# Order of layer norm, K/V projection and output projection in an attention-plus-adapter kernel on eight cores

### What is the reference?

```python
xn = layernorm(x)                                  # x: 8 x 2048 x 4096, float32
# attention: 32 heads of 128 share one K and one V head
q = xn @ Wq                                        # 4096 x 4096
k, v = split(xn @ Wkv)                             # 4096 x 256
scores = q @ k.T * scale + alibi_bias, causal
attn_out = (softmax(scores) @ v) @ Wo              # Wo: 4096 x 4096
# adapter: 64 experts of rank 8, top 16 by a router
gate = topk_softmax((xn @ Wq_w.T) @ keys.T)        # per token, 64 wide
ffn_out = ((xn @ A_w.T) * gate) @ B_w.T * 2        # bottleneck of 512
out = x + attn_out + ffn_out
```

### Which lines change?

Five things change together.

1. The layer norm of both chunks is done at the start of the chunk; the tiles between heads 16 and 23 and the drain of the Q groups at head 15 are gone.
2. V of tile t-1 is computed after the transposes of tile t, and the first half of K after tile 3. The V weights get a buffer of their own.
3. The output projection goes token tile by token tile: a whole 4096 x 512 slice of Wo lies in half of `xnT`, two slices alternate, each tile accumulates 36 matmuls in one of two banks, and the Wo loads wait for the buffer alone. The residual has two buffers instead of three.
4. The copy of the broadcast reciprocal (`zb_sb`) moves from VectorE to ScalarE.
5. The first loads of the adapter weight in a chunk wait for the last router matmul.

```diff
-        if c == 0:
-            for t in range(NT):
-                emit_ln_tile(tok0, t)
-            dv_xnT_done = p.cur("dv")
-        else:
-            dv_xnT_done = ln1_dv[0]
+        for t in range(NT):
...
+            if t == 0:
+                dv_tile_prev = p.cur("dv")
+                continue
+            if t == 1:
+                p.need("gpsimd", ("wstream_h", 0))
+                g_k = p.op("gpsimd", lambda E: E.dma_start(
+                    out=wkv_view,
...
+                g_v = p.op("gpsimd", lambda E: E.dma_start(
+                    out=wkv_view_v,
...
+            vt = t - 1
+            p.wait("tensor", "dgw1", g_v)
+            p.wait("tensor", "dv", dv_tile_prev)
...
+            for k in range(NK):
+                pe_v = p.op("tensor", lambda E, b=bank, kk=k, tt=vt: E.matmul(
+                    ps_a[b][:, 0:HD], xnT[:, kk, tt * 128:(tt + 1) * 128],
+                    wkv_view_v[:, kk, :],
...
+            p.wait("vector", "pe", pe_v)
+            dv_v = p.op("vector", lambda E, b=bank, tt=vt, t0=tok0: E.tensor_copy(
+                vT[:, t0 + tt * 128: t0 + (tt + 1) * 128], ps_a[b][:, 0:HD]), inc="dv")
+            p.release(("ps_a", bank), "dv", dv_v)
+            if t == 3:
...
+                for k in range(NK):
+                    pe_k = p.op("tensor", lambda E, kk=k: E.matmul(
+                        ps_c[0][:], wkv_view[:, kk, :], xnT[:, kk, 0:512],
...
-        for half in range(2):
+        for half in (1,):
...
-        for t in range(NT):
+        for t in (NT - 1,):
...
         dv_gate = p.cur("dv")
+        p.release(("astream", 0), "pe", p.cur("pe"))
+        p.release(("astream", 1), "pe", p.cur("pe"))
...
-                    if c == 0:
-                        while qpend:
-                            kind_, sp_, fn_ = qpend.pop(0)
-                            fn_()
-                        p.release(("xnT_w",), "pe", qproj_last_pe[0])
-                        p.release(("xnstage",), "pe", p.cur("pe"))
...
-                    p.wait("vector", "pe", pe_bc)
-                    p.need("vector", ("unb", 2))
-                    dv_zb = p.op("vector", lambda E: E.tensor_copy(zb_sb, ps_tf[1][:]),
-                                 inc="dv")
+                    p.wait("scalar", "pe", pe_bc)
+                    p.need("scalar", ("unb", 2))
+                    dv_zb = p.op("scalar", lambda E: E.copy(zb_sb, ps_tf[1][:]),
+                                 inc="ac")
...
-                if c == 0 and 16 <= h <= 23:
-                    ln1_dv[0] = emit_ln_tile(CH, h - 16)
...
-        p.wait("gpsimd", "pe", p.cur("pe"))
-        p.wait("gpsimd", "dv", p.cur("dv"))
-        p.wait("gpsimd", "ac", p.cur("ac"))
...
+            p.need("gpsimd", ("wo", par))
+            for quarter in range(4):
+                g_wo = p.op("gpsimd", lambda E, qq=quarter, pp=par, ff=fsp: E.dma_start(
+                    out=wo_view[pp][:, qq * 8:(qq + 1) * 8, :],
...
             for t in range(NT):
...
+                bank = t % 2
+                p.need("tensor", ("ps_a", bank))
...
+                for k in range(NK):
+                    p.op("tensor", lambda E, b=bank, kk=k, pp=par, tt=t: E.matmul(
+                        ps_a[b][:], QC[:, kk, tt * 128:(tt + 1) * 128], wo_view[pp][:, kk, :],
+                        start=(kk == 0), stop=False))
```

More of the change, by code:

```diff
@@ L138, in build_program @@
     v_zrow = [scratch[0:1, 5568:6080], scratch[0:1, 6080:6592]]
-    v_xrd = [scratch[:, 4096:4608], scratch[:, 4608:5120], scratch[:, 6144:6656]]
+    v_xrd = [scratch[:, 4096:4608], scratch[:, 4608:5120]]
     v_ost = [scratch[:, 5120:5632], scratch[:, 5632:6144]]
@@ L172, in build_program @@
     wkv_view = wstream[:, 0:4096].rearrange("p (k n) -> p k n", n=128)
+    wkv_view_v = wstream[:, 4096:8192].rearrange("p (k n) -> p k n", n=128)
     b_view = [wstream[:, 0:2048].rearrange("p (k n) -> p k n", n=512),
@@ L176, in build_program @@
                astream[:, 4096:8192].rearrange("p (k n) -> p k n", n=512)]
-    wo_slab = [astream[:, 0:4096].rearrange("p (k n) -> p k n", n=512),
-               astream[:, 4096:8192].rearrange("p (k n) -> p k n", n=512)]
+    wo_view = [xnT[:, 0:16, :].rearrange("p k n -> p (k n)").rearrange("p (k n) -> p k n", n=512),
+               xnT[:, 16:32, :].rearrange("p k n -> p (k n)").rearrange("p (k n) -> p k n", n=512)]
     dv_eps = p.op("vector", lambda E: E.memset(c_eps, 1.0e-5), inc="dv")
@@ L256, in build_program @@
-    ln1_dv = [None]
     for c in range(2):
@@ L259, in build_program @@
         if c > 0:
-            for sem in ("dsab", "dsr0", "dsr1", "dsr2", "do0", "do1"):
+            for sem in ("dsab", "dsr0", "dsr1", "do0", "do1"):
                 for eng in ("vector", "scalar", "tensor"):
                     p.wait(eng, sem, p.cur(sem))
-        if c == 0:
-            for t in range(NT):
-                emit_ln_tile(tok0, t)
-            dv_xnT_done = p.cur("dv")
-        else:
-            dv_xnT_done = ln1_dv[0]
[L271 to L274, removed]
+        for t in range(NT):
+            row0 = tok0 + t * 128
+            xsl = 0
+            v_xstage = v_xstage2[xsl]
+            p.need("sync", ("xstage", xsl))
+            p.need("sync", ("xstage_dv", xsl))
+            v = p.op("sync", lambda E, r=row0, xs=v_xstage: E.dma_start(
+                out=xs, in_=dx[r:r + 128, :]), inc="dsx", incby=16)
+            p.wait("vector", "dsx", v)
+            dv_red = p.op("vector", lambda E, xs=v_xstage: E.reduce_sum(
+                c_nsum, xs, axis=AX.X, negate=True), inc="dv")
+            p.release(("xstage_dv", xsl), "dv", dv_red)
+            p.wait("scalar", "dsx", v)
+            p.need("scalar", ("xnstage",))
+            ac_sq = p.op("scalar", lambda E, xs=v_xstage: E.activation(
+                v_xnstage, xs, AF.Square, accum_out=c_sumsq), inc="ac")
+            p.wait("vector", "dv", dv_red)
+            dv_msq = p.op("vector", lambda E: E.scalar_tensor_tensor(
+                c_msq, c_nsum, 1.0 / (float(D) * float(D)), c_nsum, ALU.mult, ALU.mult),
+                inc="dv")
+            p.wait("vector", "ac", ac_sq)
+            p.wait("vector", "dv", dv_msq)
+            dv_var = p.op("vector", lambda E: E.scalar_tensor_tensor(
+                c_var, c_sumsq, 1.0 / float(D), c_msq, ALU.mult, ALU.subtract), inc="dv")
+            p.wait("scalar", "dv", dv_var)
+            p.wait("scalar", "dv", dv_eps)
+            ac_ln = p.op("scalar", lambda E: E.activation(c_t1, c_var, AF.Ln, bias=c_eps),
+                         inc="ac")
+            p.wait("scalar", "ac", ac_ln)
+            ac_rstd = p.op("scalar", lambda E: E.activation(c_rstd, c_t1, AF.Exp, scale=-0.5),
+                           inc="ac")
+            p.wait("vector", "ac", ac_rstd)
+            dv_lb = p.op("vector", lambda E: E.scalar_tensor_tensor(
+                c_lbias, c_nsum, 1.0 / float(D), c_rstd, ALU.mult, ALU.mult), inc="dv")
+            p.wait("scalar", "dv", dv_lb)
+            ac_apply = p.op("scalar", lambda E, xs=v_xstage: E.activation(
+                v_xnstage, xs, AF.Identity, bias=c_lbias, scale=c_rstd), inc="ac")
+            p.release(("xstage", xsl), "ac", ac_apply)
+            p.wait("tensor", "dgp", ld_ident)
+            p.wait("tensor", "ac", ac_apply)
+            last_pe = None
+            for kb in range(8):
+                bank = kb % 2
+                p.need("tensor", ("ps_t", bank))
+                pe_tr = None
+                for j in range(4):
+                    k = kb * 4 + j
+                    pe_tr = p.op("tensor", lambda E, b=bank, jj=j, kk=k: E.transpose(
+                        ps_t[b][:, jj * 128:(jj + 1) * 128],
+                        v_xnstage[:, kk * 128:(kk + 1) * 128], ident[:]), inc="pe")
+                p.wait("vector", "pe", pe_tr)
+                p.need("vector", ("xnT_w",))
+                dv_ev = p.op("vector", lambda E, b=bank, kb_=kb, tt=t: E.tensor_copy(
+                    xnT[:, kb_ * 4:kb_ * 4 + 4, tt * 128:(tt + 1) * 128],
+                    ps_t[b][:, 0:512].rearrange("p (a b) -> p a b", b=128)), inc="dv")
+                p.release(("ps_t", bank), "dv", dv_ev)
+                last_pe = pe_tr
+            p.release(("xnstage",), "pe", last_pe)
+            if t == 0:
[5 more added lines that the diff above has]
+                    out=wkv_view,
+                    in_=dwkv.rearrange("(k p) n -> p k n", p=128)[:, :, 0:HD]),
+                    inc="dgw0", incby=16)
+                p.need("gpsimd", ("wstream_h", 1))
+                g_v = p.op("gpsimd", lambda E: E.dma_start(
+                    out=wkv_view_v,
+                    in_=dwkv.rearrange("(k p) n -> p k n", p=128)[:, :, HD:2 * HD]),
+                    inc="dgw1", incby=16)
+            vt = t - 1
+            p.wait("tensor", "dgw1", g_v)
+            p.wait("tensor", "dv", dv_tile_prev)
+            bank = vt % 2
+            p.need("tensor", ("ps_a", bank))
+            pe_v = None
+            for k in range(NK):
```

(163 more changed lines are left out.)

3 lines of the change are left out of this document (1 added, 2 removed).

### What does the profiler show before the change?

How to read it: one execution, slowest core, us unless ns; L and a number is a source line. 1 busy time by engine, 2 the same in 40 slices (tenths; PEclk the granted TensorE clock), 3 DMA queues, 4 the chain that set the end, 5 groups by cost and what they waited for, 6 DMA issues and landing times.

```text
span 5294.5 us, 42471 instructions; the slowest of 8 cores (5282.0 to 5294.5 us)
## 1 busy us (share of the span) xinstructions
PE 3554.6 (67%) x14836; PEld 1471.1 (28%) x15108; DVE 1287.9 (24%) x2247; ACT 1183.8 (22%) x1884; POOL 167.5 (3%) x175
## 2 busy tenths in 40 slices
PE   1575666666544556999866666666676667769999
PEld 1332222223111102444422222233321212214444
DVE  4211121111455552000011112222323333230000
ACT  4102222220233220000002223334433333320000
POOL 0000000000000000000000000000000000000000
PEclk7787777778666668999988777667788888879999
DMA  5353322223110004666642221221100101016665
GB/s 120 55 73 57 49 43 48 49 49 56 30 48 36 12 0 82 129 130 132 110 64 49 49 49 33 37 46 25 31 12 5 16 0 16 0 26 135 131 126 123
DMA packets 288491, 302.10 MB, mean 57 GB/s; under 512 B 28192, under 2 KB 249376, under 8 KB 282400
## 3 DMA queue, kind: packets, MB, share of 16 engines
q0 software_dynamic: 244800, 165.26, 23.2%
q1 hardware_dynamic: 25056, 100.54, 5.8%
q10 hardware_dynamic: 18432, 33.56, 1.7%
HBM read 429.53 MB, written 33.55 MB: 87 GB/s over the span
## 4 chain that ended last, share of the span: by engine, by line
PE 55%; DVE 15%; DMA 13%; ACT 10%; issue 6%; DVEq 0%; ACTq 0%; POOL 0%; another core or an unknown queue 0%; POOLq 0%; SPq 0%
PE ps_a L447 19%; DMA wstream<-wq 5%; DVE scratch L625 4%; DMA out<-scratch 4%; PE ps_c L574 4%; PE ps_t L579 4%; ACT astream L775 4%; PE ps_a L870 3%; PE ps_c L870 3%; PE ps_s L870 3%; PE ps_t L870 3%; PE ps_s L592 3%; ACT astream L611 3%; PE ps_c L719 3%; DVE scratch L765 2%
## 5 line engine op out<-in xcount | busy, mean ns | idle before, releaser
L447 PE MATMUL ps_a<-xnT,wstream 128*128 128x512 bf16 x3985 | 1060.7, 429 | 146.5 <-DMA wstream<-wq 134.0
L447 PEld LDWEIGHTS ps_a<-xnT,wstream 128*128 128x128 bf16 x4096 | 442.4, 109 | 746.4 <-issue 385.8
L611 ACT ACTIVATE astream<-ps_s,scratch 128x512 bf16<-128x512 f32 x542 | 365.3, 687 | 981.1 <-PE ps_s L592 586.5
L719 PE MATMUL ps_c<-scratch,vT 128*128 128x256 bf16 x735 | 208.3, 383 | 497.9 <-DVE scratch L694 197.3
L775 ACT ACTIVATE astream<-scratch,cols 128x128 bf16<-128x128 f32 (+10 forms) x240 | 206.9, 862 | 1219.9 <-DVE scratch L765 1218.0
L574 PE MATMUL ps_c<-astream,vT 128*128 128x512 bf16 x668 | 291.7, 437 | 188.9 <-ACT astream L611 180.6
L458 DVE TENSOR_SCALAR QC<-ps_a 128x512 bf16<-128x512 f32 x128 | 88.5, 691 | 1282.4 <-PE ps_a L447 1105.6
L870 PE MATMUL ps_a<-astream,QC 128*128 128x512 bf16 x752 | 232.7, 390 | 97.1 <-DVE scratch L896 63.6
L579 PE MATMUL ps_t<-astream,onescol 128*1 128x512 bf16 x680 | 289.8, 426 | 6.6 <-ACT astream L611 5.1
L633 PE MATMUL ps_t<-scratch,onesr 1*128 1x512 bf16 x68 | 39.5, 580 | 333.5 <-DVE scratch L629 333.5
L602 DVE TENSOR_TENSOR ps_s<-ps_s,scratch 128x512 f32<-128x512 f32 x194 | 133.8, 698 | 467.7 <-PE ps_s L592 449.7
(11 more groups left out here) (108 smaller groups left out, 3094.5 us busy)
## 6 DMA issues: line engine op xcount, KB each, us to landing
wstream<-wq POOLq DMA_DIRECT2D x64, 1024.0 KB, 14.4
astream<-wo POOLq DMA_DIRECT2D x64, 1024.0 KB, 10.5
scratch<-x SPq DMA_DIRECT2D x16, 2048.0 KB, 8.7
scratch<-x SPq DMA_DIRECT2D x128, 256.0 KB, 6.9
out<-scratch ACTq DMA_DIRECT2D x128, 256.0 KB, 5.6
scratch<-ab SPq DMA_DIRECT2D x30, 1088.0 KB, 5.0
astream<-awt POOLq DMA_DIRECT2D x16, 1024.0 KB, 11.8
wstream<-bwt POOLq DMA_DIRECT2D x16, 512.0 KB, 10.8
```

The source lines that it names most:

```text
L447: E.matmul(ps_a[b][:], wq_half_view[hh][:, kk % 16, mm * 128:(mm + 1) * 128], xnT[:, kk, t2 * 512:(t2 + 1) * 512], start=(kk == 0), stop=( ...
L611: ii=idx: E.activation(astream[:, ss * 1024:ss * 1024 + 512], b[:, 0:512], AF.Exp, bias=v_bc[:, hh, ii:ii + 1]), inc="ac")
L719: E.matmul(ps_c[b][:, 0:256], vT[:, jj * 128:(jj + 1) * 128], u[:, c0:c0 + 256], start=st, stop=fin), inc="pe")
```

### How long did it take before?

| what | value |
|---|---|
| median of 2 runs | 5329.06 us (5295.14 to 5362.99) |
| time of the profiled execution | 5296.0 us |
| its span, slowest core (core 2) | 5294.5 us |
| spans of the 8 cores | 5282.0 to 5294.5 us |
| granted TensorE clock, core 2 | 0.804 of full speed |
| PE / DVE / ACT busy | 67% / 24% / 22% of the span |
| the chain that ended last | PE 55%, DVE 15%, DMA 13%, ACT 10%, issue 6% |

### What happened to the run time?

Change in run time: -3.0%.

The changed kernel is faster: its executions take 0.9701 of the time of the kernel before, 95% interval 0.9666 to 0.9735. The profiled execution took 5126.64 us against 5296.0 us before.

A forecast was written before the change was run, and what follows sets the result against it. No single engine was taken as bound: layer norm waits for loads and a DVE/ACT chain, the projection for TensorE. Terms -90 - 120 - 10 + 145 - 15 + 10 + 15 + 5 = -60 from 5296 gave 5245 us, range 5150 to 5330.

The forecast's parts named there:

- Projection: Output projection of both chunks: resident Wo slices and two alternating banks hide first load and drains; two stages give back 90 us.
- I estimate 515 us a stage: Output projection: one stage falls from 561 us, with 508.94 us of PE busy, to 515 us.
- Layer norm of chunk 1 at its head: Start of chunk 1: layer norm 155, V and K 25, remaining K and V 10, less 45 before: +145 us.
- V would add 2 us to each tile and the half of K 10: Layer norm tiles: V on slow-clock TensorE adds about 2 us a tile, half of K another 10: 25 us a chunk.
- Attention of chunk 0: Chunk 0's heads: eight layer-norm tiles taken out save 120 us, spreading the Q groups 15 us.
- the gain of 15 us for spreading the Q groups: Chunk 0's attention: drained groups idled PE 44 of 161 us; spread they lose no load wait but run less densely.
- The ScalarE copy: Reciprocal copy moved to ScalarE: costs some 10 us.
- The later adapter loads: Adapter weight loads that start later: cost 15 us.
- K and V in chunk 0 with the load contention: Chunk 0 before attention: overlap gains 10 us, contention with the K and V weights costs 5 us.
- the strongest way to a slower time: V and K stall each layer-norm tile, Q groups lose TensorE's clock, projection gains only first loads: 5420 us; slower, chance 0.07.

### Why was the prediction wrong?

It forecast 5245 us, 60 us of gain summed in parts, with a range from 5150 us; the gain was 169 us (5296.0 to 5126.64 us). The mechanisms it named are those that acted, but six parts of the sum were too pessimistic, and these errors have one sign: 28 us in the projection, 26 in the layer norm at the head of chunk 1, 21 in the attention of chunk 0, and 7 to 17 us in each of three small parts, 109 us together. That the range was missed is the sum of them, not one broken step; the largest is the size of the projection stage.

The main cause of the outcome is the output projection. The two stages fell from 559.8 and 561.0 us to 500.7 and 501.9 us, 118 us together, and the changed kernel with the old projection put back took 5267.18 us in place of 5126.64 us. Of this, the loading of Wo before attention ends is worth 85.5 us in the two stages: with the loads held until then they took 545.4 and 542.7 us. The second cause is that the Q groups are no longer drained in one burst: with the drain put back the kernel took 5169.2 us, 42.6 us more. The move of the layer norm brings nothing by itself: alone, in the kernel before, it cost about 32 us (5327.94 us). But both causes need it. As the kernels are written, a layer norm between the heads fills `xnT` in the middle of attention: the Q groups must be drained ahead of it, and Wo cannot lie there.

Point by point:

- **Projection, predicted -90, measured -118 us.** The step that failed was "I estimate 515 us a stage", which stayed above the 508.94 us of busy TensorE as if they were a floor. Busy time is not a floor where a clock changes: part of it was matmuls at 425 ns behind each pause, in place of 216. The pauses came from the two slots that hold results until they are stored: with eight output slots in the kernel before, nothing else changed, those of the first projection fell from 3.4 to 5.6 us to 1.2 to 1.5 us, and busy time itself fell to 498.02 us. The floor follows from the time of one matmul in a gapless stretch: 2304 matmuls of 215.9 ns are 497.4 us. Of the 59 us of a stage, 34 us are the pauses and their slow matmuls, shown by that run; the rest fits the 15.5 us of the first load (2029.6 to 2045.1 us) and the seven pauses of 1.2 to 1.5 us that remain with eight slots, about 24 us.
- **Layer norm of chunk 1 at its head, predicted +145, measured +119 us.** The step that failed was that V would add 2 us to each tile and the half of K 10. VectorE's timeline in the changed kernel, evictions of V (L288) and K (L302) and the reduction behind them:

```profile
2398.27 0.29 DVE L288 CAST vT<-ps_a 128x128 bf16<-128x128 f32 x1 [2.10 <-PE ps_a L282]
2399.64 4.42 DVE L210 TENSOR_REDUCE cols<-scratch 128x1 f32<-128x4096 f32 x1 [1.08 <-DMA scratch<-x]
...
2418.36 4.42 DVE L210 TENSOR_REDUCE cols<-scratch 128x1 f32<-128x4096 f32 x1 [0.17 <-DMA scratch<-x]
...
2435.82 0.29 DVE L288 CAST vT<-ps_a 128x128 bf16<-128x128 f32 x1 [2.10 <-PE ps_a L282]
2443.43 0.69 DVE L302 CAST kT<-ps_c 128x512 bf16<-128x512 f32 x1 [7.32 <-PE ps_c L297]
2444.04 4.41 DVE L210 TENSOR_REDUCE cols<-scratch 128x1 f32<-128x4096 f32 x1
```

  After V the reduction still waits for its load (1.08 us), and the reductions follow each other every 18.7 us with V (2399.64 to 2418.36) as in the kernel without it, so V is free here; only K delays one, by 7 us. The stall is 7 us in this chunk and not 25. With K and V put back behind the norm, chunk 1 took 192 us up to the router in place of 168, so the overlap hides 24 us there, where the prediction allowed 10. The eight tiles without K and V take some 149 us (eight times 18.6), not 155.
- **Attention of chunk 0, predicted -135, measured -156 us.** The tiles between heads cost what was read, 15.0 us each: the reciprocals of successive heads were 47.4 us apart with a tile and 32.4 us without. The step that failed was the gain of 15 us for spreading the Q groups, which set most of the 44 us of idle TensorE in the burst against groups that run less densely. Reciprocals in the changed kernel, one head with a group (first two lines) and one without (last two):

```profile
1294.41 3.34 DVE L649 RECIPROCAL scratch<-scratch 1x512 f32<-1x512 f32 x1
...
1334.11 3.34 DVE L649 RECIPROCAL scratch<-scratch 1x512 f32<-1x512 f32 x1
...
1803.02 3.34 DVE L649 RECIPROCAL scratch<-scratch 1x512 f32<-1x512 f32 x1
...
1835.07 3.34 DVE L649 RECIPROCAL scratch<-scratch 1x512 f32<-1x512 f32 x1
```

  A head takes 32.05 us without a group, and on average 39.08 us with one (14 intervals): 7.0 us for a group whose matmuls lie over 8 to 10 us. So the groups do run slower, as predicted (6.91 us in a burst), but a head grows by less than they take. Fifteen groups cost about 105 us spread and 144 us drained (1215.6 to 1359.8 us in the kernel before, 35.3 us of it waits for weights), a gain of 39 us: spreading wins about what those waits cost. The 42.6 us with the drain put back agree.
- **The ScalarE copy, predicted +10, measured at most +3.** Chunk 1's attention, which has 34 of the 68 copies, grew by 3.0 us, and a head of chunk 0 without a group takes 32.05 us after and 32.4 us before. No run took this part back alone.
- **The later adapter loads, predicted +15, measured -1.7 us** over both chunks' router and adapter. No run took this part back alone.
- **K and V in chunk 0 with the load contention, predicted -5, measured -15 us.** The overlap hid more than was allowed. The contention was real: the first transposes began 13 us later, as told below. How much of these 13 us reaches the router no run isolates.

What the prediction named as the strongest way to a slower time, a full stall of every layer-norm tile and cold Q groups, did not happen to a degree that mattered: one reduction of a chunk came 7 us late, and a spread group cost a head 7.0 us, hardly more than the 6.91 us in a burst.

### What carries over to other kernels?

Read the floor of a matmul stage from a stretch without gaps (time per matmul times their number), not from the stage's busy time, because pauses of some microseconds can also make the matmuls behind them slower (here 425 ns in place of 216 after 5.6 us). When all accumulators of a pass finish close together, look at the slots behind them: here two output slots and stores of 5.6 us (the median from issue to landing) held back the banks of the next pass, and eight slots alone gave 1.4%. When a sum has many small estimates, ask each for its row; here six errors of 7 to 28 us, each against the change, hid two thirds of the gain.

### What did the runs show of the hardware?

- A pause of 5.6 us left TensorE at the lower of its two levels for about 3 us of matmuls (425 ns in place of 216, clock 0.56), one of 1.5 us did not (clock 1.00). The Trainium skill, "TensorE: Matmul & The Clock Gate", section "HAM oscillation — how this bites in real kernels", describes this for pauses that wait on loads; here the pause came from stores, and both traces agree with it.
- One more large load on a queue can hold up a small one that was issued ahead of it. The kernels begin by loading three constants on the GpSimd queue: the identity matrix that the transposes need, the router weights, and 2 KB of `keysT`. In the kernel before, one load of K/V weights follows them; in the changed kernel two do. On the slowest core the identity matrix lands 10 to 11 us after its issue in both, but `keysT` 17.0 us after it before and 31.1 us now. The program waits for all three constants ahead of the first transpose, and so this began 13 us later than the 22.43 us of the kernel before, though its data was ready at 21.8 us (the scaling at 17.97 us takes 3.80 us):

```profile
35.30 1.01 PE L249 MATMUL ps_t<-identsb,astream 128*128 128x128 bf16 x8 [35.30 <-DMA keysT<-keyst]
```

  With K and V put back behind the layer norm, only one weight load follows the constants again; `keysT` then lands after 16.7 us and the first transposes begin at once:

```profile
22.18 1.01 PE L249 MATMUL ps_t<-identsb,astream 128*128 128x128 bf16 x8 [22.18 <-ACT astream L236]
```

  The delay is not the same everywhere: in the three other runs that issue both loads early, the first transposes begin between 22.9 and 35.2 us on cores 0, 2 and 4. A wait for the identity matrix alone would not depend on `keysT`; no run tried it.
